# Row maxima negated by ScalarE instead of VectorE, one tick further ahead, in a fused attention block

## The diff under test

VectorE still reduces the maxima of a block to `row_max`, and now signals that. ScalarE waits for it and writes `neg_max` with an Identity activation, ahead of its exponentials in each tick with t % 8 == 4, and once before tick 0; an Exp on one element follows that first one. VectorE waits for the previous `neg_max` before it overwrites `row_max`. The maxima are taken 13 ticks ahead in place of 12, with 26 of them before tick 0.

```diff
-MAX_AHEAD = 12
+MAX_AHEAD = 13
...
-        neg_max_ready = sem("neg_max_ready")
+        row_max_ready, neg_max_ready = sem("row_max_ready"), sem("neg_max_ready")
...
+            def negate(block):
+                act.wait_ge(row_max_ready, block + 1)
+                nc.scalar.activation(neg_max[:], row_max[:], ACT.Identity, scale=-1.0 / ONES, bias=shift_c[:]
+                                     ).then_inc(neg_max_ready, 1)
+
             def tick(t):
+                if t % 8 == 4 and (t + 4) // 8 < 4 * HEADS:
+                    negate((t + 4) // 8)
                 src = s_ps[:, t % 2, :, :].rearrange("p k n -> p (k n)")
...
             act.wait_ge(v_lo_done, NT)
             act.wait_ge(scale_ready, 1)
+            negate(0)
+            load_table(ACT.Exp)
             for t in range(TICKS):
                 tick(t)
...
                         dve.wait_ge(aux_used, m + 1)
-                        link(nc.vector.tensor_reduce(row_max[:], maxes[:, 4 * four:4 * four + 4, :], AX, ALU.max))
-                        nc.vector.tensor_scalar(neg_max[:], row_max[:], -1.0 / ONES, shift_c[:], ALU.mult, ALU.add
-                                                ).then_inc(neg_max_ready, 1)
+                        if 4 * n + four:
+                            dve.wait_ge(neg_max_ready, 4 * n + four)
+                        nc.vector.tensor_reduce(row_max[:], maxes[:, 4 * four:4 * four + 4, :], AX, ALU.max
+                                                ).then_inc(row_max_ready, 1)
```

## What the kernel has to compute

```python
qkv = x @ W_w.T + W_b
Q, K, V = jnp.split(qkv, 3, axis=-1)
q, k, v = map(split_heads, (Q, K, V))        # 16 heads of 64
dots = jnp.einsum('bhik,bhjk->bhij', q, k) * DH ** -0.5
attn = jax.nn.softmax(dots, axis=-1)         # over 2048 keys
out = jnp.einsum('bhij,bhjk->bhik', attn, v)
return merge_heads(out) @ out_w.T + out_b
```

## Where the time went without the edit

| what | value |
|---|---|
| median of 3 runs | 1436.43 us (1430.58 to 1437.99) |
| the profiled execution's own time | 1435.3 us |
| its span | 1433.1 us |
| busy PE / DVE / ACT / POOL | 1349.8 / 1114.1 / 1153.7 / 1146.1 us |
| chain that ended last: PE / DVE / ACT | 68% / 24% / 3% |
| granted clock of PE from 300 us on to the last ticks | 1.00 |
| starts of ScalarE's first exponential in plain ticks | 703.31, 705.34, 707.37 us |
| an activation of ScalarE on one column (L670) | 202 ns |
| instructions of `neg_max`, first and last start | 64, 180.0 and 1351.5 us |

### Its profile

How to read it: one execution, slowest core, us unless ns; L and a number is a source line. 1 busy time by engine, 2 the same in 40 slices (tenths; PEclk the granted TensorE clock), 3 DMA queues, 4 the chain that set the end, 5 groups by cost and what they waited for, 6 DMA issues and landing times.

```text
span 1433.1 us, 38465 instructions
## 1 busy us (share of the span) xinstructions
PE 1349.8 (94%) x16430; PEld 842.4 (59%) x16430; DVE 1114.1 (78%) x1730; ACT 1153.7 (81%) x1180; POOL 1146.1 (80%) x610
## 2 busy tenths in 40 slices
PE   5799879999999999999999999999999999999988
PEld 1547445666666666666666666665656565666646
DVE  6753768888888888888888888888888878887743
ACT  1234478988999898989898989898979898989954
POOL 6314358898989898979897989798988898889855
PEclk8888999999999999999999999999999999999999
DMA  4000100111010101010101010101010101010000
GB/s 129 0 1 1 39 32 17 26 32 25 24 35 23 34 21 39 18 39 21 38 19 38 21 38 19 38 19 40 19 38 19 41 17 40 18 39 2 18 1 30
DMA packets 32108, 39.76 MB, mean 28 GB/s; under 512 B 8385, under 2 KB 22721, under 8 KB 31937
## 3 DMA queue, kind: packets, MB, share of 16 engines
q1 hardware_dynamic: 29568, 35.96, 9.5%
q10 hardware_dynamic: 2368, 1.33, 0.3%
HBM read 6.73 MB, written 1.05 MB: 5 GB/s over the span
## 4 chain that ended last, share of the span: by engine, by line
PE 68%; DVE 24%; ACT 3%; issue 2%; DMA 1%; POOL 0%; DVEq 0%; ACTq 0%; SPq 0%
PE ps L537 12%; PE ps L551 12%; PE ps L552 12%; DVE maxes L962 9%; PE ps L564 7%; PE ps L566 7%; PE ps L568 6%; DVE q L956 3%; DVE neg_max L967 3%; DVE k L955 3%; PE ps L544 2%; PE ps L417 2%; PE ps L419 2%; PE ps L418 1%; PE ps L393 1%
## 5 line engine op out<-in xcount | busy, mean ns | idle before, releaser
L1104 POOL TENSOR_TENSOR p_lo<-p,p_hi 128x1024 f16<-128x1024 f32 x477 | 1006.6, 2134 | 138.7 <-ACT p_hi L748 136.0
L962 DVE TENSOR_REDUCE maxes<-ps 128x1 f32<-128x512 f32 x1024 | 666.2, 685 | 156.7 <-PE ps L537 148.0
L745 ACT ACTIVATE p<-ps,exp_scale 128x1024 f32<-128x1024 f32 x512 | 570.8, 1115 | 110.4 <-PE ps L552 104.3
L748 ACT ACTIVATE p_hi<-ps,exp_scale 128x1024 f16<-128x1024 f32 x512 | 567.1, 1108 | 0.0
L564 PE MATMUL ps<-v_head,p_hi 128*128 128x65 f16 x4096 | 430.7, 193 | 11.9 <-DVE o_sb L1006 10.6
L566 PE MATMUL ps<-v_head,p_hi 128*128 128x64 f16 x4096 | 430.4, 195 | 0.0
L564 PEld LDWEIGHTS ps<-v_head,p_hi 128*128 128x128 f16 x4096 | 379.0, 96 | 85.2 <-issue 22.1
L568 PE MATMUL ps<-v_head,p_lo 128*128 128x65 f16 x4096 | 427.9, 192 | 0.0
L566 PEld LDWEIGHTS ps<-v_head,p_hi 128*128 128x128 f16 x4096 | 380.2, 97 | 46.5 <-issue 10.3
L537 PE MATMUL ps<-k,qm 128*128 128x512 f16 x1024 | 388.2, 380 | 18.8 <-DVE maxes L962 18.5
L551 PE MATMUL ps<-q,k 128*128 128x512 f16 x1024 | 388.9, 380 | 7.5 <-DMA q<-shift 4.7
(11 more groups left out here) (163 smaller groups left out, 1034.2 us busy)
## 6 DMA issues: line engine op xcount, KB each, us to landing
v_head<-v_all SPq DMA_DIRECT2D x16, 516.0 KB, 2.9
q<-k SPq DMA_DIRECT2D x64, 128.0 KB, 2.3
k<-k SPq DMA_DIRECT2D x64, 64.0 KB, 1.9
qm<-k SPq DMA_DIRECT2D x64, 64.0 KB, 2.0
k<-q SPq DMA_DIRECT2D x16, 256.0 KB, 2.9
xT_sb<-in_xT SPq DMA_DIRECT2D x4, 256.0 KB, 7.1
wkq<-in_wkq SPq DMA_DIRECT2D x16, 64.0 KB, 1.8
q<-shift SPq DMA_DIRECT2D x64, 1.0 KB
```

The costliest lines, as they stand in the source:

```text
L745: nc.scalar.activation(p32[:, t % RING, :], src, ACT.Exp, scale=exp_scale[:])
L748: nc.scalar.activation(p_hi[:, t % RING, :], src, ACT.Exp, scale=exp_scale[:]).then_inc(hi_done, 1)
L962: ins = nc.vector.tensor_reduce(maxes[:, t, kb:kb + 1], src, AX, ALU.max).then_inc(aux_used, 1)
L1104: nc.gpsimd.tensor_tensor(p_lo[:, t % RING, :], p32[:, t % RING, :], p_hi[:, t % RING, :], ALU.subtract).then_inc(lo_pool, 1)
```

## On the chip

New time over old: 0.9895, so faster.

The kernel after takes 1419.76 us (median of 4 runs, 1419.41 to 1422.55), the kernel before 1436.37 us: a ratio of 0.9895, 95% interval 0.9866 to 0.9925.

The account below looks back on a forecast made before the run. TensorE was taken to set the time in the attention ticks, with ScalarE nearly full and VectorE without spare time at the projections. Terms of 16 + 1.9 + 1.28 - 0.9 - 1.3 gave 17 us less: 1420 us, from 1409 to 1433.

Parts of the forecast that it names:

- 1,584 ns for an operation of four columns: VectorE's neg_max: 64 operations of 1,584 ns on average leave VectorE; most of their 101 us is not on the path.
- Fifteen such places give 16 us: Behind the projections, once a head: about 0.8 us lost in the tick and 0.3 us beside it, 16 us in all.
- The 0.3 us "in the ticks beside it": Ticks beside the long one at the projections, once a head: about 0.3 us more lost, part of the 16 us.
- Two more maxima before the ticks cost about 1.3 us of VectorE: Before tick 0: two more maxima on VectorE cost about 1.3 us, taken off the gain.
- 0.9 us back: At the start: the first negation now waits for GpSimd's last operation, ending at 199.18, which loses 0.9 us.
- The table load of 1.28 us off the path: At the start: the table load leaves the path, a gain of 1.28 us.
- The 1.9 us of TensorE's wait at tick 3: At the start: TensorE waits 3.40 us for tick 3's maxima; about 1.9 us of it are neg_max and go.
- ScalarE's 64 operations stay hidden: In the attention ticks: ScalarE gets 64 times about 0.25 us, expected to stay hidden.
- The terms gave 17 us: Whole kernel: 16 + 1.9 + 1.28 - 0.9 - 1.3 = 17 us gained.

## Afterwards

### Why the prediction was right, and where it was not

The forecast, 1420 us, met the measured 1419.76 us, and faster was right. The main cause is the one that it named: VectorE no longer has the negation of the row maxima behind the projections of a head, where TensorE waits for VectorE. With this one negation in four moved to ScalarE, ticks 8 to 511 took 12.5 us less; with the whole change they took 12.85 us less. But several of its terms were off, and that the total came out so near is in part luck.

- **Why the negation was long.** The prediction took 1,584 ns for an operation of four columns as given. It is a wait: this `tensor_scalar` of VectorE, from SBUF to SBUF, ended only when GpSimd's running subtraction of 2.13 us ended, in 63 of 64 cases. With its input in PSUM, still on VectorE and at the same place, each took 0.22 us, and the kernel 1421.78 us, 0.9875 of the kernel before. So ScalarE was one way to the gain, not its cause. By the Trainium skill, SBUF — State Buffer, section "Who interferes with whom", a `tensor_scalar` can take VectorE's two-port mode, which shares a port pair with GpSimd, and "the other **fully blocks** (not throttle)"; the trace agrees, and the same section's exception, an instruction with at most one SBUF input outside those modes, agrees with the 0.22 us.
- **"Fifteen such places give 16 us", 1.1 us each.** Right in place and for the tick itself (0.8 us forecast), too large in all: with only the negation behind the projections on ScalarE, ticks 8 to 511 took 12.5 us less, 0.76 us in even heads and 0.97 us in odd ones, all in the one tick. The 0.3 us "in the ticks beside it" did not come. The other negations, which the prediction put at nothing, were worth 3.3 us when they alone moved, mostly at tick 12 of the odd heads, where the outputs are transposed. Taking the wait away everywhere gave 16.5 us: that this is near 16 is luck.
- **The failed step: "Two more maxima before the ticks cost about 1.3 us of VectorE".** From the first `xn_hi` of the second layer norm ahead of the heads to GpSimd's last v operation 44.02 us passed after the change and 43.74 before: about 0.3 us. The four other kernels with 24 such maxima took 43.07 to 43.93 us there, the other one with 26 took 44.09, so it is under 1.1 us by any pair. The 13th tick costs elsewhere, and the prediction put that at nothing. It moves the reduction to `row_max`, 0.2 us with its gaps, into an earlier tick, in each head also into the last projection tick, ahead of the division of the outputs, where VectorE has no gap and TensorE waits for the division: 3.6 us over ticks 8 to 511 (1134.94 against 1131.32 us with 12 ticks ahead, and 1131.26 with 13 ticks and the reduction behind the division). Nobody needed that tick: with 12 the kernel took 1415.06 us, 0.9842 of the kernel before.
- **The start.** "0.9 us back" for the first negation behind GpSimd: 0.86 us measured (3.72 against 2.86 us from GpSimd's last operation to the first score). The table load of 1.28 us off the path: 1.36 us measured (3.71 to 2.35 us). The 1.9 us of TensorE's wait at tick 3: the negation was worth 2.1 us (3.40 to 1.29 us) in the kernel in which it moved and the split of the second head's weights on VectorE stayed as short as before. In the profiled execution of the change this split met GpSimd, TensorE waited 3.18 us, and ticks 0 to 8 were 1.15 us shorter.
- **ScalarE's 64 operations stay hidden.** Right. They took 0.294 us each, 19 us in all, and ticks 8 to 511 are equally long with VectorE negating from PSUM (1131.28 us) and with ScalarE negating 12 ticks ahead (1131.32 us). In the intervals a negation shows as 0.17 us that one tick has more and the next one less.
- **The sum.** The terms gave 17 us; the medians differ by 16.6 us, but the profiled executions by 12.6 us of span. In ticks 8 to 511 the change gives 12.85 us: 16.5 less 3.6. At the start it gives 1.4 us net (1.36 and 1.15 less 0.86 and 0.28), and 1.5 us were lost ahead of the second layer norm, where both kernels run the same code. So the traces show 14.2 us for the change. The 2.4 us that the medians have on top are not explained by any run. The profiled execution of the change was 2.9 us slower than the median of the other three, with the lower granted clock (0.978 against 0.980 and 0.981), and the start took up to 5 us more or less from one profile to another: there it could lie.

### What to carry to other kernels

A small VectorE instruction with a long duration is worth a look at what GpSimd does in that moment: if the two end together, it is waiting, and the cheapest cure may be where its operand lies, not which engine runs it. Work put "one tick earlier" is also put into another tick: before a look-ahead is raised, look which tick its last step falls into, and what waits behind it there. A forecast that hits the total can still hide wrong terms. A stretch without the start and the end of the kernel shows them where the medians can't: ticks 8 to 511 agreed within 0.1 us in the three kernels here that have neither the wait for GpSimd nor the early reduction, while their medians were 1415.06, 1417.55 and 1421.78 us.

### What the runs showed of the hardware

A VectorE `tensor_scalar` on 128x4, SBUF to SBUF, took 0.23 us alone and 1.22 to 2.15 us beside a GpSimd `tensor_tensor` of 2.13 us; from PSUM it took 0.221 to 0.223 us in all 64 cases. The reduction of VectorE from SBUF to SBUF (`row_max`) took 0.17 us in all 64 cases of the kernel before, 48 of which began while GpSimd was at work. ScalarE's Identity on 128x4 took 0.294 us and came between exponentials without a table load. The split of a head's weights on VectorE, 128x128 each, took 0.23 to 0.29 us an instruction, or 0.89 to 2.19 us where a subtraction of GpSimd was running when they began.
